# Modulated attention and experts: another order of the beginning (transpose, scores, first searches, loads by chunk)

## The edit

- TensorE transposes the first 128 normalised rows before it computes the first half of the modulation, and no longer between it and the projections. The spare matmuls around them are given out anew.
- The second half of the modulation goes behind the first scores. Before the rest of `x` is transposed the scores of steps 0, 1 and 2 are made, twelve tiles instead of eight, in the four banks in turn; so TensorE and ScalarE no longer make those of step 2 later. The scores of steps 3 to 5 alternate between two banks.
- The spare matmuls between these scores and before the later transposes are dropped.
- VectorE's first round in steps that search four tiles is staggered: `max` of tile k+1, then `match_replace` of tile k, and so on, instead of four `max` and then four `match_replace`.
- The rows from 128 on are loaded by chunks of 128, each with its own semaphore, the first of them on ScalarE's queue; the second half of the modulation's weights moves from there to SyncE's queue, behind the rows. VectorE takes the statistics of chunks 1 and 2 before the query blocks, and those of chunk 3 in between the instructions of step 0's search.
- GpSimd spreads the query blocks 4 to 7 before it works on the statistics of the later rows, and clears the padding of `SHIFT` and `LEFT` after their normalisation instead of before.
- ScalarE evacuates the later keys, queries and values before the shifted scores of step 0 instead of behind them.

The diff, without the new import and the names of semaphores:

```diff
@@ -43,6 +44,8 @@
 TURNS = 2
+TWO_BANKS = 6
+FILLED = 3
 HELD = 8
@@ -75,6 +78,11 @@
     n = together(s)
+    if n == TILES and r == 0:
+        before = TILES * min(s, FIRST_SEARCHED) + ROUNDS * ROUND * max(0, s - FIRST_SEARCHED)
+        if not searched(s):
+            return before + k + 1
+        return before + (min(2 * k + 3, 2 * n) if replaced else max(2 * k, 1))
     before = TILES * min(s, FIRST_SEARCHED) + ROUNDS * ROUND * max(0, s - FIRST_SEARCHED)
@@ -96,7 +104,7 @@
-KEEP_BUSY = {('c', 0): 6, ('x', 0): 1, ('h', 0): 3, ('k', 0): 2, ('out', 3): 2, ('norm', 3): 3, ('hidden', 3): 3, ('t', 0): 3, ('t1', 0): 2, ('t2', 0): 2, ('s3', 0): 1, ('s5', 0): 1, ('s9', 0): 2, ('s10', 0): 2, ('s11', 0): 2, ('scores', 13): 1, ('scores', 14): 1, ('scores', 15): 1, ('scores', 16): 1, ('scores', 17): 1, ('scores', 18): 1, ('scores', 19): 1, ('scores', 20): 1, ('scores', 21): 1, ('scores', 22): 1, ('scores', 23): 1, ('scores', 24): 1, ('scores', 25): 1, ('scores', 26): 1, ('scores', 27): 1}
+KEEP_BUSY = {('c', 0): 8, ('h', 0): 4, ('k', 0): 2, ('out', 3): 2, ('norm', 3): 3, ('hidden', 3): 3, ('scores', 13): 1, ('scores', 14): 1, ('scores', 15): 1, ('scores', 16): 1, ('scores', 17): 1, ('scores', 18): 1, ('scores', 19): 1, ('scores', 20): 1, ('scores', 21): 1, ('scores', 22): 1, ('scores', 23): 1, ('scores', 24): 1, ('scores', 25): 1, ('scores', 26): 1, ('scores', 27): 1}
@@ -169,7 +177,7 @@
         for k in range(TILES):
-            if st + AHEAD < STEPS:
+            if FILLED <= st + AHEAD < STEPS:
                 yield "score", TILES * (st + AHEAD) + k
@@ -400,11 +408,13 @@
         def _(sp):
-            sp.dma_start(xin[:, 0, :], x_d[0:P, :]).then_inc(s["x_first"], 16)
+            sp.dma_start(xin[:, 0, :], x_d[0:P, :]).then_inc(s["x_0"], 16)
             load(sp, "ident", "w_ident")
...
                 load(sp, name, "w_first")
-            sp.dma_start(xin[:, 1:NQ, :], x_d[P:N, :].rearrange("(q p) d -> p q d", p=P)).then_inc(s["x_rest"], 16)
+            for q in range(2, NQ):
+                sp.dma_start(xin[:, q, :], x_d[P * q:P * q + P, :]).then_inc(s["x_%d" % q], 16)
+            sp.dma_start(W["wmod_cols"][:, 2 * D:4 * D], w_d["wmod_cols"][:, 2 * D:4 * D]).then_inc(s["w_mod_2"], 16)
             for name in ("wvT", "wmod_rows", "woT", "bo"):
@@ -443,7 +453,7 @@
-            return (pS, pT[:, 0, :], F[:, 1, :], M[:, :])[k] if st < AHEAD else pS
+            return (pS, pT[:, 0, :], F[:, 1, :], M[:, :])[k] if st < FILLED else F[:, 0, :] if st < TWO_BANKS and k % 2 else pS[:, :]
@@ -475,6 +485,10 @@
                 pool.tensor_tensor(rstd1[:, lo:hi], veps1[:, lo:hi], minus_half[:, lo:hi], ALU.pow).then_inc(s["rstd1"], 1)
+
+            def spread(lo, hi):
+                pool.wait_ge(s["q_evac"], 1 if hi <= BLOCKS else 2)
+                query_blocks(pool, lo, hi).then_inc(s["qb_rest"], 1)
@@ -492,9 +506,7 @@
-            for buffer, value in ((SHIFT, MASKED), (LEFT, 0.0)):
-                for h in range(buffer.shape[1]):
-                    pool.memset(buffer[:, h, :, 0:P], value).then_inc(s["padded_keys"], 1)
+            spread(FIRST_BLOCKS, BLOCKS)
             root_1(1, NQ)
@@ -502,6 +514,9 @@
                     .then_inc(s["ln1"], 1)
+            for buffer, value in ((SHIFT, MASKED), (LEFT, 0.0)):
+                for h in range(buffer.shape[1]):
+                    pool.memset(buffer[:, h, :, 0:P], value).then_inc(s["padded_keys"], 1)
@@ -560,10 +575,6 @@
                 pool.tensor_copy(selb[:, :], W["sel"][:, :]).then_inc(s["sel_cast"], 1)
-
-            def spread(lo, hi):
-                pool.wait_ge(s["q_evac"], 1 if hi <= BLOCKS else 2)
-                query_blocks(pool, lo, hi).then_inc(s["qb_rest"], 1)
@@ -673,7 +684,6 @@
-            spread(FIRST_BLOCKS, BLOCKS)
             multiplied, weighed = expert_tiles(), expert_tiles()
@@ -722,41 +732,51 @@
+            def top(st, k, r):
+
+                slot = st % DEEP
+                if r == 0:
+                    if k == 0:
+                        after(dve, s["nmax"], PAIRS * (st - DEEP + 1))
+                    dve.wait_ge(s["scopied"], TILES * st + k + 1)
+                else:
+                    dve.wait_ge(s["search"], search_count(st, r - 1, True, k))
+                dve.max(TOPV[:, slot, k, 8 * r:8 * r + 8], source(st, k, r)).then_inc(s["search"], 1)
+
+            def take(st, k, r):
+
+                slot = st % DEEP
+                n = tile_of(st, k)[2]
+                if r == 0 and k == 0:
+                    after(dve, s["left_done"], selected_count(st - DEEP))
+                dve.wait_ge(s["search"], search_count(st, r, False, k))
+                dve.match_replace(out=WORK[:, slot, k, 0:n], in_to_replace=TOPV[:, slot, k, 8 * r:8 * r + 8],
+                                  in_values=source(st, k, r), imm_value=TAKEN).then_inc(s["search"], 1)
+
...
-                slot = st % DEEP
...
-                        for k in tiles:
-                            n = tile_of(st, k)[2]
-                            if r == 0:
-                                if k == 0:
-                                    after(dve, s["nmax"], PAIRS * (st - DEEP + 1))
-                                dve.wait_ge(s["scopied"], TILES * st + k + 1)
-                            else:
-                                dve.wait_ge(s["search"], search_count(st, r - 1, True, k))
-                            dve.max(TOPV[:, slot, k, 8 * r:8 * r + 8], source(st, k, r)).then_inc(s["search"], 1)
-                            yield
-                        for k in tiles if searched(st) else ():
-                            n = tile_of(st, k)[2]
-                            if r == 0 and k == 0:
-                                after(dve, s["left_done"], selected_count(st - DEEP))
-                            dve.wait_ge(s["search"], search_count(st, r, False, k))
-                            dve.match_replace(out=WORK[:, st % DEEP, k, 0:n], in_to_replace=TOPV[:, slot, k, 8 * r:8 * r + 8],
-                                              in_values=source(st, k, r), imm_value=TAKEN).then_inc(s["search"], 1)
-                            yield
+                        late = 1 if r == 0 and len(tiles) == TILES else len(tiles)
+                        for i in range(len(tiles) + late):
+                            if i < len(tiles):
+                                top(st, tiles[i], r)
+                                yield
+                            if searched(st) and i >= late:
+                                take(st, tiles[i - late], r)
+                                yield
...
-                if q == 0:
-                    dve.wait_ge(s["x_first"], 16)
-                else:
-                    dve.wait_ge(s["x_rest"], 16)
+                dve.wait_ge(s["x_%d" % q], 16)
...
+                yield
...
+                yield
...
+                yield
@@ -841,7 +861,7 @@
                 dve.memset(KT[group_rows(NG - 1 - g), g, :], 0.0).then_inc(s["keys_zeroed"], 1)
-            norm_1(0)
+            in_turn(norm_1(0))
             dve.wait_ge(s["w_cols"], 16)
@@ -850,15 +870,15 @@
             first_modulation()
+            in_turn(itertools.chain(norm_1(1), norm_1(2)))
             dve.wait_ge(s["q_full"], 1)
...
                     .then_inc(s["qb_first"], 1)
-            for q in range(1, NQ):
-                norm_1(q)
-            for st in range(STEPS):
+            in_turn(search(0), norm_1(3))
+            for st in range(1, STEPS):
                 in_turn(search(st), beside_search(st))
@@ -1047,8 +1067,8 @@
             load(act, "cols", "w_cols")
-            for lo, sem in ((0, "w_mod_1"), (2 * D, "w_mod_2")):
-                act.dma_start(W["wmod_cols"][:, lo:lo + 2 * D], w_d["wmod_cols"][:, lo:lo + 2 * D]).then_inc(s[sem], 16)
+            act.dma_start(W["wmod_cols"][:, 0:2 * D], w_d["wmod_cols"][:, 0:2 * D]).then_inc(s["w_mod_1"], 16)
+            act.dma_start(xin[:, 1, :], x_d[P:2 * P, :]).then_inc(s["x_1"], 16)
             act.wait_ge(s["w_cols"], 16)
@@ -1057,7 +1077,7 @@
             evacuate_q(0)
-            for H in range(TILES, TILES * AHEAD):
+            for H in range(TILES, TILES * FILLED):
                 copy_scores(H)
@@ -1068,6 +1088,9 @@
+            evacuate_k(1)
+            evacuate_q(1)
+            evacuate_v(1)
             evacuated, bent = expert_tiles(), expert_tiles()
@@ -1104,10 +1127,6 @@
                         act.activation(biasT[:, :], F[:, 1, 0:P], ACT.Copy).then_inc(s["biasT_done"], 1)
-                if st == 0:
-                    evacuate_k(1)
-                    evacuate_q(1)
-                    evacuate_v(1)
@@ -1159,11 +1178,9 @@
                 pe.wait_ge(s["k_evac"], (0 if n <= PROJECTED[0][1] else NG) + (1 if H == 0 else NG))
-                if st > AHEAD:
+                if st >= FILLED:
                     keep_busy("scores", H)
-                elif st == AHEAD:
-                    begin_busy("s%d" % H, F[:, 0, 0:P])
```

(18 more changed lines are left out.)

## The program it belongs to

```python
mod = (silu(c) @ wmod).reshape(8, 6, 1, 128)
sa, ca, ga, sb, cb, gb = (mod[:, i] for i in range(6))     # ga, gb: then kept at least 0.25 away from 0
h = layernorm(x) * (1 + ca) + sa                            # x: 8 x 512 x 128
q, k, v = h @ Wq.T + bq, h @ Wk.T + bk, h @ Wv.T + bv       # 16 heads of 8
scores = causal(q @ k.T / sqrt(8))
vals, idx = top_k(scores, 32)                               # for each query and head
attn = softmax(only the 32 kept, the others -inf)
x = x + ga * ((attn @ v) @ Wo.T + bo)
h = layernorm(x) * (1 + cb) + sb
# 8 experts of hidden size 176, two per token by softmax(h @ gate_w.T) + gate_b, and a shared one
x = x + gb * (routed_experts(h) + shared_expert(h))
```

## The kernel as it stood

| | before |
|---|---|
| time, median of 3 runs (lowest to highest) | 227.88 us (227.61 to 227.96) |
| profiled execution: its time, and the span of its slowest core | 228.26 us, 226.5 us |
| spans of the 8 cores | 223.5 to 226.5 us |
| busy: VectorE, TensorE, ScalarE, GpSimd | 204.5, 194.4, 150.1, 140.4 us |
| share of the chain of waits: VectorE, TensorE | 77%, 15% |
| of it: `match_replace` L746, `max` L739 | 41%, 33% |
| granted TensorE clock of the shown core | 0.991 of full speed |

### Profiler output for the unedited kernel

How to read it: one execution, slowest core, us unless ns; L and a number is a source line. 1 busy time by engine, 2 the same in 40 slices (tenths; PEclk the granted TensorE clock), 3 DMA queues, 4 the chain that set the end, 5 groups by cost and what they waited for, 6 DMA issues and landing times.

```text
span 226.5 us, 5189 instructions; the slowest of 8 cores (223.5 to 226.5 us)
## 1 busy us (share of the span) xinstructions
PE 194.4 (86%) x1476; PEld 165.0 (73%) x1476; DVE 204.5 (90%) x817; ACT 150.1 (66%) x459; POOL 140.4 (62%) x324
## 2 busy tenths in 40 slices
PE   5999899977989999999796896987998987687895
PEld 4997777665758887778575675766897877676783
DVE  3388999999999999999999999999999999963585
ACT  2247687747888878866795777576777594841581
POOL 3950999999873883767644844546849839851200
PEclk9999999999999999999999999999999999799999
DMA  5795000000000000000000000000000000000000
GB/s 116 155 253 198 3 0 4 0 0 1 4 0 3 0 0 4 1 1 3 0 0 4 12 1 0 3 0 1 3 1 1 14 0 0 3 0 0 16 1 12
DMA packets 3670, 4.65 MB, mean 21 GB/s; under 512 B 643, under 2 KB 3231, under 8 KB 3642
## 3 DMA queue, kind: packets, MB, share of 16 engines
q1 hardware_dynamic: 3210, 4.00, 6.6%
q10 hardware_dynamic: 432, 0.32, 0.7%
HBM read 4.06 MB, written 0.26 MB: 19 GB/s over the span
## 4 chain that ended last, share of the span: by engine, by line
DVE 77%; PE 15%; issue 3%; DMA 2%; ACT 2%; POOL 0%; ACTq 0%; DVEq 0%
DVE WORK L746 41%; DVE TOPV L739 33%; PE F L1146 2%; DMA w_wmod_cols<-in_wmod_cols 2%; PE pO L1210 1%; PE pS L1168 1%; PE pY L1416 1%; PE pT L1321 1%; PE pT L1403 1%; DVE S L881 1%; PE pT L1141 1%; PE pY L1146 1%; PE pT L1404 1%; ACT LEFT L953 1%; ACT S L925 0%
## 5 line engine op out<-in xcount | busy, mean ns | idle before, releaser
L746 DVE MATCH_REPLACE8 WORK<-TOPV,WORK 128x48 f32<-128x48 f32 (+29 forms) x180 | 78.2, 453 | 0.0
L739 DVE MAX8 TOPV<-WORK 128x8 f32<-128x48 f32 (+29 forms) x180 | 72.0, 456 | 0.0
L1210 PE MATMUL pO<-VX,PT 128*128 128x128 f32 x320 | 49.2, 289 | 1.4 <-ACT PT L961 1.0
L1168 PE MATMUL pS<-KT,QB 128*128 128x128 f32 (+24 forms) x116 | 41.0, 435 | 8.0 <-ACT S L925 6.7
L1210 PEld LDWEIGHTS pO<-VX,PT 128*128 128x128 f32 x320 | 41.2, 194 | 3.4 <-ACT PT L961 3.1
L941 ACT ACTIVATE SHIFT<-S,NMAX 128x16 f32<-128x16 f32 (+31 forms) x64 | 29.5, 508 | 1.0
L1183 PE MATMUL pT<-w_ident,SHIFT 128*128 128x128 f32 x156 | 28.9, 286 | 0.0
L961 ACT ACTIVATE PT<-pT 128x128 f32<-128x128 f32 (+3 forms) x64 | 27.3, 431 | 1.1 <-PE pT L1198 1.0
L953 ACT ACTIVATE LEFT<-WORK 128x48 bf16<-128x48 f32 (+29 forms) x60 | 23.0, 427 | 6.9 <-DVE WORK L746 6.8
L739 DVE MAX8 TOPV<-S 128x8 f32<-128x16 f32 (+31 forms) x64 | 25.1, 439 | 2.4 <-ACT S L925 2.2
L925 ACT ACTIVATE S<-pS 128x80 f32<-128x80 f32 (+29 forms) x58 | 23.2, 399 | 6.0 <-PE pS L1169 5.6
(11 more groups left out here) (215 smaller groups left out, 412.0 us busy)
## 6 DMA issues: line engine op xcount, KB each, us to landing
w_w<-in_w SPq DMA_DIRECT2D x3, 832.0 KB
w_wmod_cols<-in_wmod_cols ACTq DMA_DIRECT2D x2, 128.0 KB, 4.7
xres<-in_x SPq DMA_DIRECT2D x4, 64.0 KB, 2.9
out<-osum SPq DMA_DIRECT2D x4, 64.0 KB, 1.6
xin<-in_x SPq DMA_DIRECT2D x1, 192.0 KB, 5.1
w_sel<-in_sel SPq DMA_DIRECT2D x1, 175.5 KB
w_wmod_rows<-in_wmod_rows SPq DMA_DIRECT2D x1, 128.0 KB
xin<-in_x SPq DMA_DIRECT2D x1, 64.0 KB, 2.2
```

The source lines that it names most:

```text
L739: dve.max(TOPV[:, slot, k, 8 * r:8 * r + 8], source(st, k, r)).then_inc(s["search"], 1)
L746: dve.match_replace(out=WORK[:, st % DEEP, k, 0:n], in_to_replace=TOPV[:, slot, k, 8 * r:8 * r + 8], in_values=source(st, k, r), imm_value ...
L1168: pe.matmul(bank[:, 0:wide], QB[:, j, :, :], KT[:, g, 0:wide], start=True, stop=False)
L1210: ins = pe.matmul(pO[:, VW * k:VW * k + VW], PT[:, H % 2, P * c:P * c + P], VX[:, c, k % NG, :], start=c == 0, stop=c == blocks - 1)
```

## On the chip

New time over old: 0.9876, so faster.

The changed kernel takes 225.32 us (median of 5 runs; before 227.96 us, median of 5). The ratio is 0.9876, 95% interval 0.9852 to 0.99: 1.2% faster, 2.6 us. The profiled execution took 225.01 us, the span of its slowest core is 223.2 us (before 226.5).

The account below looks back on a forecast made before the run. The search on VectorE, busy 90% of the span, was taken to bound the kernel. Gains of 1.9 us by step 1's second round and 1.1 at step 2, less 0.4 at step 3, gave 227.9 - 2.6 = 225.3 us, between 224.4 and 226.5.

Parts of the forecast that it names:

- The net gain of the beginning: Search on VectorE through step 3: 3.0 us gained by step 2, 0.4 us given back at step 3, about 2.6 us net.
- The first term: Second round of step 1 on VectorE: starts at about 13.2 instead of 15.18 us, counted as 1.9 us.
- The start: First scores about 1 us earlier: second modulation, some 0.9 us, moves behind them; earlier transpose saves about 0.2 us more.
- The statistics: About 1.8 us before VectorE's first maximum: two thirds move into the 2.55 us query projection wait, the rest between first maxima.
- Step 2's stops: VectorE at step 2: stops of 0.50 and 0.58 us vanish as its scores are ready, 1.1 us more.
- Step 3's stop: VectorE at step 3: scores near 20.5 us, search arrives about 22.9; the 0.52 us stop grows to perhaps 0.9, costing 0.4.
- Later work follows unchanged: After the beginning: later work should follow unchanged, so the net 2.6 us gained there reaches the end.
- The way to end slower, a fall of the clock among the first scores: Spare matmuls gone, TensorE falls to 1.2 GHz; step 3 at about 28 us, time near 229 us; slower in all 0.04.
- The other form of it: A late chunk of x holds VectorE ahead of the query blocks; time near 229 us; slower in all 0.04.

## Review

### Why the prediction was right in its total and wrong in its steps

The kernel became 2.6 us faster, from 227.96 to 225.32 us, and 225.3 was predicted. The direction and the place of the gain were right: the search on VectorE bounds the kernel, and it starts earlier and stops less. The main cause is that the score tiles of steps 0 to 2, twelve instead of eight, are made before the rest of `x` is transposed (a step is 32 queries and has four such tiles). With only eight, and with TensorE's clock kept up by spare matmuls, the ratio to the kernel before was 0.9975; with twelve it was 0.9844, which is 3.0 us lower, both with five spare matmuls added in a later wait.

That the total agrees is luck, as two errors cancel: the beginning gave almost twice what was forecast, and 1.4 us were lost later in a place that the forecast did not look at.

- **The net gain of the beginning (forecast 2.6 us, measured 4.75).** On the slowest core step 4 of the search started at 33.64 us before and at 28.89 after. The terms of the forecast were 1.9 us by the second round of step 1, 1.1 us at step 2 and -0.4 us at step 3; measured are 3.20, 1.28 and 0.27 us. (The forecast's own 15.18 less 13.2 us is 2.0, not 1.9.) The first term was the most mis-sized: 1.68 us of it had come by the query blocks, 1.52 us between them and that round.
- **The start (forecast: first scores 1 us earlier, the earlier transpose worth 0.2 of it).** TensorE's first score tile came 2.5 us earlier, at 8.36 instead of 10.84 us: 0.8 us more than the query blocks, which came 1.68 us earlier, as the second modulation no longer stands between. Of the 1.68 us, 0.48 is an earlier modulation. The other 1.2 us are the path from the modulation to the blocks, 2.78 us before and 1.58 after, and this term was mis-sized. The order of the transpose is worth 0.14 us, close to the 0.2 forecast. The rest is the rate of TensorE: on that core two matmul records took 0.43 us from start to start before and 0.26 after (the spare ones, 1.28 us for six and 1.06 us for eight). With the old order and spare matmuls put back, three of eight cores were at the slow rate again and had their blocks 2.77 to 2.78 us behind the modulation; two cores at the full rate had 1.72. The new order and spare matmuls do not rule the slow rate out: in five profiled executions with them and with the new loads, 39 of 40 cores had their blocks at most 1.94 us behind the modulation, and one 2.45 us. The trace of before showed the slow rate: the second modulation's four matmul records at 9.34 us took 0.86 us to the next start, after, at 13.02 us, the same four took 0.53.
- **The statistics (forecast to help the start).** They are worth nothing by step 4. With all of them put back behind the query blocks the first maximum came 1.7 us later, but the score tiles were then ready, the search caught up, and step 4 stood 21.0 us behind the blocks either way. Of the 1.52 us gained between the blocks and the second round of step 1 (5.59 us before, 4.07 after) the statistics thus hold about 0.4 us (4.44 us with them put back); the rest, earlier scores and the staggered round, no run splits, but about 0.5 us of it is the slowest core's alone, as the other seven cores had 5.03 to 5.08 us before. The loads by chunk, needed for the earlier statistics, may then bring nothing by step 4 either; both put back together were not tried. The time of that kernel, 224.94 us, is not clearly told apart from that of the same kernel with the statistics ahead, 223.69 us, run on another chip.
- **Step 2's stops (forecast 1.1 us).** Right in size for what they were before: the stretch from step 2 to step 3 shrank from 7.20 to 5.92 us. The twelve score tiles are worth more in the changed kernel, since a search that arrives earlier would have waited longer: with only eight tiles at once and the clock kept up, step 2 stopped for 2.1 us, step 4 came 2.2 us later, and VectorE stopped another 0.5 us at the router's logits. Of the parts tried this is the largest, though it includes the moved evacuations of the later keys, queries and values and the dropped spare matmuls.
- **Step 3's stop (forecast to grow to 0.9 us).** This step failed: it shrank from 0.52 to 0.26 us. Step 3's scores came at 19.05 us, not at the 20.5 forecast: without step 2's tiles and their spare matmuls between, the later keys are projected directly behind the values (15.72 instead of 20.08 us).
- **Later work follows unchanged (the failed premise).** From step 4 on the span was 192.9 us before and is 194.3 after. VectorE stopped 1.39 us at 53 us for chunk 0's router logits. The chain: GpSimd spreads query blocks from 18.44 instead of 22.87 us and is then nearly always busy, so that its outputs of step 3 begin only 4.4 us earlier (42.87 against 47.31 us), while TensorE is free for them 5.3 us earlier; TensorE's wait grows from 0.56 to 1.46 us; in and after it the granted clock falls to 1.2 GHz on four of eight cores; 16 matmuls take 3.5 instead of 2.05 us, and the logits come late by as much. With five spare matmuls in that wait the clock held behind it on all cores, the stop was gone, and the kernel took 223.69 us (ratio 0.9844). So this is where the 1.4 us were given back; in time it is 1.6 us by the medians but 0.7 us by the ratios, whose intervals overlap.
- **The way to end slower, a fall of the clock among the first scores.** It did not occur in the profiled execution of the changed kernel, where TensorE was idle for at most 0.54 us between the first twelve score tiles. It is real close by: behind the later projections TensorE waited 1.20 us, in the kernel before too, and with the old transpose order the clock then fell on one core, with the old loads on three (granted 0.50 to 0.73 between 20 and 26 us), where step 3 stopped for 1.0 to 1.1 us. And with eight tiles at once TensorE, without spare matmuls there, waited 1.57 us ahead of the later transposes, four of eight cores fell to 1.2 GHz, some for 8 us and more, and the kernel took 230.42 us, against 227.31 us with the spare matmuls. The other form of it, VectorE held ahead of the query blocks by late rows, is what the loads by chunk prevent: with one transfer for the later rows (and the modulation's weights back on ScalarE's queue) VectorE waited up to 2.35 us and the kernel took 225.38 instead of 223.69 us, a part of it by the falls of the clock just named.

The Trainium skill, "TensorE: Matmul & The Clock Gate", section "What's actually happening", says that the array is throttled by default and released by activity, with two states of 1.2 and 2.4 GHz, and that the moment of the change does not start with the kernel and so varies from run to run. The traces agree: behind the same wait of 1.4 to 1.5 us four cores were granted 0.50 and four kept 1.00.

The Trainium skill, "DMA: Bandwidth & Descriptors", section "Issuing engines are not separate DMA queues", says that transfers issued from different engines run on the same DMA engines and interleave. No run here tests that by itself. What the traces of the slowest cores show is that the four transfers of 64 KB of `x`, three from SyncE (median) and one from ScalarE, landed after 3.5 us on either path, where the one transfer of 192 KB from SyncE had taken 5.1 us.

What stays open: the share of the staggered round by itself, which was not tried (from step 4's first maximum to its second round the search took 2.01 us before and after, so where the scores are ready it saves nothing; what it hides of a wait is not known), and how much of the 0.48 us by which the modulation came earlier is the change, as its weights landed at different times from core to core in every run.

### What to carry to other kernels

When a start is pulled forward, look down the path for the next engine that is not pulled forward as much, here GpSimd with a full queue of its own work: the wait moves there, and on TensorE the wait of 1.5 us cost another 1.5 us by the clock on half of the cores. Read the time of one short matmul wherever TensorE works beside the bottleneck, and put spare matmuls into such waits before judging an order of work. Work moved out of a stretch in which the bottleneck would otherwise wait for input is worth nothing until that input comes earlier too.

### What the runs showed of the hardware

- The column of the granted clock reads 1.00 in the first 10 us of the kernel before (the stretch, then two rows of TensorE's timeline, core 3), while a pair of matmul records took 0.43 us from start to start there; in the run with the old transpose order a pair of the same shape took 0.22 us at full rate.

```profile
0.00:10.00 10.00, 7.34 (x33) 7.08 (x34) 2.82 (x12) 2.67 (x5) 6.00 (x23) 1.00 0.61 132
```

```profile
7.21 1.49 PE L1146 MATMUL pY<-warm 128*128 128x128 f32 x6
8.49 0.64 PE L1303 MATMUL pO<-hT,w_wkT 128*128 128x128 f32 x2
```

  In the first microseconds the time of one matmul tells the rate, not that column. In the run with the old order and spare matmuls the slow core had waited 0.83 us and the fast one 1.07 us: the length of the last wait alone does not decide it.
- The same wait of 1.42 to 1.52 us led to a fall of the clock on four cores and to none on four others of one execution, and what was left of the wait with five spare matmuls in it (0.29 to 0.40 us), or the kernel before's wait of 0.45 to 0.57 us, led to none on any core.
